# Loading, splitting and penalising in another order in the head of a graph attention kernel

**Profiler page.** How to read it: one execution, slowest core, us unless ns; L and a number is a source line. 1 busy time by engine, 2 the same in 40 slices (tenths; PEclk the granted TensorE clock), 3 DMA queues, 4 the chain that set the end, 5 groups by cost and what they waited for, 6 DMA issues and landing times.

```text
span 5028.6 us, 96097 instructions
## 1 busy us (share of the span) xinstructions
PE 4745.6 (94%) x37776; PEld 2110.2 (42%) x37776; DVE 3155.3 (63%) x10272; ACT 4281.7 (85%) x4689; POOL 906.7 (18%) x734
## 2 busy tenths in 40 slices
PE   5999999999999999999999999999999999999997
PEld 1344444444444444444444444444444444444443
DVE  4666666666566666666666666666666666666660
ACT  0788888888888898888888888888888888898888
POOL 4021112111211111111211121112111221111110
PEclk9999999999999999999999999999999999999999
DMA  5233323252323423323333252323432234222310
GB/s 127 57 96 85 85 55 87 70 112 55 81 68 89 86 68 73 83 70 86 83 72 75 63 114 55 83 64 78 100 81 57 72 93 94 62 71 68 81 31 3
DMA packets 162094, 381.56 MB, mean 76 GB/s; under 512 B 90392, under 2 KB 133400, under 8 KB 137640
## 3 DMA queue, kind: packets, MB, share of 16 engines
q1 hardware_dynamic: 161640, 375.40, 31.6%
HBM read 350.19 MB, written 25.15 MB: 75 GB/s over the span
## 4 chain that ended last, share of the span: by engine, by line
PE 74%; ACT 19%; issue 5%; DVE 1%; DMA 1%; SPq 1%; POOL 0%; POOLq 0%; DVEq 0%; ACTq 0%
PE sums_ps L652 22%; PE tile L636 20%; ACT tile L407 19%; PE tile L625 17%; PE row L606 12%; PE row L585 1%; DVE unread L470 1%; PE row L592 1%; PE row L663 1%; PE row L577 0%; DMA x_prep<-in_x 0%; DMA adj_in<-in_adj 0%; SPq L228 0%; PE row L615 0%; DMA q_sb<-qk_parts 0%
## 5 line engine op out<-in xcount | busy, mean ns | idle before, releaser
L470 DVE CUSTOM_DVE_ANT_0 unread<-row,pen 125x500 bf16<-125x500 f32 x4608 | 2868.5, 676 | 1408.5 <-PE row L606 1381.3
L407 ACT ACTIVATE tile<-tile 125x1000 f32<-125x1000 f32 x2304 | 2171.7, 986 | 725.3 <-PE tile L625 725.1
L415 ACT ACTIVATE probs<-tile 125x1000 f32<-125x1000 f32 x2304 | 2198.5, 1018 | 4.9 <-PE tile L636 4.8
L636 PE MATMUL tile<-diag,pen 128*128 128x125 bf16 x18432 | 1440.5, 220 | 207.8 <-ACT tile L407 151.2
L606 PE MATMUL row<-k_sb,q_sb 128*128 128x500 bf16 x4608 | 1489.4, 378 | 34.7 <-DVE block_max L470 17.7
L636 PEld LDWEIGHTS tile<-diag,pen 128*128 128x128 bf16 x18432 | 1047.9, 98 | 1059.0 <-ACT tile L407 996.6
L625 PE MATMUL tile<-q_sb,k_sb 128*128 128x500 bf16 x4608 | 1332.5, 376 | 0.3 <-ACT probs L415 0.3
L652 PE MATMUL sums_ps<-probs,v_sb 125*32 125x500 f32 x9216 | 1206.5, 596 | 0.2 <-ACT probs L415 0.2
L625 PEld LDWEIGHTS tile<-q_sb,k_sb 128*128 128x128 bf16 x4608 | 362.7, 97 | 1114.5 <-ACT probs L415 844.3
L340 POOL TENSOR_SCALAR pen<-adj_in 125x3000 bf16<-125x3000 f32 x192 | 516.6, 2691 | 1618.1 <-PE tile L636 1424.4
L606 PEld LDWEIGHTS row<-k_sb,q_sb 128*128 128x128 bf16 x4608 | 451.3, 98 | 449.7 <-DVE block_max L470 62.7
(11 more groups left out here) (42 smaller groups left out, 671.7 us busy)
## 6 DMA issues: line engine op xcount, KB each, us to landing
adj_in<-in_adj SPq DMA_DIRECT2D x192, 1312.5 KB
adj_in<-in_adj SPq DMA_DIRECT2D x192, 152.3 KB
k_sb<-qk_parts SPq DMA_DIRECT2D x256, 93.8 KB, 5.3
qk_parts<-parts SPq DMA_DIRECT2D x144, 125.0 KB
q_sb<-qk_parts SPq DMA_DIRECT2D x96, 187.5 KB, 3.3
x_prep<-in_x SPq DMA_DIRECT2D x48, 125.0 KB
q_sb<-qk_parts SPq DMA_DIRECT2D x48, 125.0 KB, 3.5
x_in<-in_x SPq DMA_DIRECT2D x48, 125.0 KB
```

Of the source, the lines that this page charges most:

```text
L407: act.activation(tile_ps[t % 2][0:ROWS, :, 0:SPAN], tile_ps[t % 2][0:ROWS, :, 0:SPAN], ACT.Prelu, scale=1.0 / SLOPE, alpha=SLOPE).then_inc ...
L415: act.activation(probs[0:ROWS, quad % 2, 2 * half:2 * half + 2, :], tile_ps[t % 2][0:ROWS, :, 0:SPAN], ACT.Exp, scale=SLOPE / ATT ** 0.5). ...
L470: dve.tensor_tensor_reduce(out=unread[:, n % RING, :], in0=row_ps[n % RING][0:ROWS, 0:SPAN], in1=pen[0:ROWS, chunk % 2, r, g * SPAN:(g + 1 ...
L636: last = pe.matmul(tile_ps[half][:, e, r * ROWS:(r + 1) * ROWS], pen[:, chunk % 2, r, t * ROWS:t * ROWS + WIDE], diag[:, chunk % 2, r, 2 * ...
```

**Old kernel.**

- time, median of 3 runs: 5029.08 us (5027.65 to 5029.89)
- the profiled execution's own time: 5030.39 us
- its span in the profile: 5028.6 us
- TensorE matmul / ScalarE / VectorE / GpSimd busy: 4745.6 / 4281.7 / 3155.3 / 906.7 us
- granted TensorE clock, mean: 0.998 of full speed
- DMA traffic: 381.56 MB, mean 76 GB/s

**Reference program.**

```
# x: (8, 3000, 64) fp32, adj: (8, 3000, 3000) fp32 of 0 and 1; 4 heads, OUT = ATT = 16
feats   = einsum('bnf,hfo->bhno', x, kernel)               # values
f_self  = einsum('bnf,hfd->hbnd', x, attention_kernel)     # queries
f_other = einsum('bnf,hfd->hbdn', x, attention_kernel_2)   # keys
masked  = adj * einsum('hbnd,hbdm->hbnm', f_self, f_other)
masked  = where(masked >= 0, masked, 0.2 * masked) / sqrt(16)
masked  = masked + where(adj == 0, -1e9, 0)
attn    = softmax(masked) * where(adj == 0, 0, 1)
y       = relu(einsum('bhnm,bhmo->bhno', attn, feats) + bias)
out     = layernorm(x + y)                                 # over the 64 features, eps 1e-5
```

**Patch.** All 6 node loads of the first graph are issued at the start, into the idle second value buffer (`x_first`), and the turned nodes stay in the idle `probs` buffer (`xT_first`). The values of the first graph are computed after all queries and keys. The second value buffer is zeroed later, once the nodes in it have been read. The adjacency blocks 0 and 1 are issued before the first part store; their penalties are made after the splits 2 and 4, and the constant rows of the penalty buffer are set before the first split. A head's keys are loaded by 3 DMAs with a repeated source instead of 8. The bias and `x_in` loads come after the adjacency blocks 4 and 5.

```
@@ -20,8 +20,6 @@
...
 EPS = 1e-5
-Q_PART = (0, 1, 2, 0, 1, 2, 0, 1)
-K_PART = (0, 0, 0, 1, 1, 1, 2, 2)
 VW = 32
...
@@ -88,6 +86,10 @@
...
 
+        x_first = v_sb[:, 1, :, :, :].rearrange("p h t c -> p (h t c)")[:, 0:TILES * F].rearrange(
+            "p (t f) -> p t f", f=F)
+        xT_first = probs[0:F, :, :, :].rearrange("p a h n -> p (a h n)")
+
         tile_ps = [ctx.enter_context(nc.psum_tensor(f"tile{i}", [128, 2, 512], fp32)) for i in range(2)]
...
@@ -98,6 +100,7 @@
...
         pads_made = sem("pads_made")
+        x_first_loaded = [sem(f"x_first_loaded{s}") for s in range(STEPS)]
         x_prep_loaded = [sem(f"x_prep_loaded{a}") for a in range(2)]
...
@@ -157,6 +160,7 @@
...
                 yield "Q", 0, s
+            for s in range(STEPS):
                 yield "V", 0, s
...
@@ -184,7 +188,7 @@
...
                 k = b * STEPS + s
-                if k >= 2:
+                if k >= STEPS + 2:
                     sp.wait_ge(row_filled, SLOT["X", (k - 2) // STEPS, (k - 2) % STEPS] + 1)
...
@@ -223,9 +227,10 @@
...
                     sp.wait_ge(tile_scores, (b - 1) * CHUNKS * TILES * 2)
-                for g in range(8):
-                    first = ((b * 2 + 1) * HEADS + h) * HEAD_ROWS + K_PART[g] * ATT
-                    sp.dma_start(k_sb[g * ATT:(g + 1) * ATT, b % 2, h, 0:N], qk_rows[first:first + ATT, :]
+                for part, lo, copies in ((0, 0, 3), (1, 48, 3), (2, 96, 2)):
+                    first = ((b * 2 + 1) * HEADS + h) * HEAD_ROWS + part * ATT
+                    sp.dma_start(k_sb[lo:lo + copies * ATT, b % 2, h, 0:N],
+                                 qk_rows[first:first + ATT, :].unsqueeze(0).broadcast_to([copies, ATT, N])
                                  ).then_inc(k_loaded[b % 2][h], 16)
...
@@ -251,34 +256,35 @@
...
 
-            load_step(0, 0)
+            def load_first(s):
+                sp.dma_start(x_first[:, BLOCKS * s:BLOCKS * s + BLOCKS, :],
+                             x_rows[s * SPAN:(s + 1) * SPAN, :].rearrange("(t p) f -> p t f", p=ROWS)
+                             ).then_inc(x_first_loaded[s], 16)
+
+            load_first(0)
             sp.dma_start(w_qk[:, 0:64].rearrange("f (h d) -> f h d", h=HEADS),
...
                          w_other.rearrange("h f d -> f h d")).then_inc(const_loaded, 16)
-            load_step(0, 1)
+            for s in range(1, STEPS):
+                load_first(s)
             sp.dma_start(w_v[:, :].rearrange("f (h d) -> f h d", h=HEADS),
                          w_feat.rearrange("h f d -> f h d")).then_inc(const_loaded, 16)
+            load_adj(0)
+            load_adj(1)
             for s in range(STEPS):
-                if s + 2 < STEPS:
-                    load_step(0, s + 2)
                 store_parts(0, s)
-                if s == 2:
-                    load_adj(0)
-                    load_adj(1)
             parts_all_stored(0)
...
                 load_k(0, h)
-            for i in range(2, 4):
+            for i in range(2, 6):
                 load_adj(i)
+            load_x(0)
             for r in range(BLOCKS):
...
                              ).then_inc(bias_loaded, 16)
-            load_x(0)
-            for i in range(4, 6):
-                load_adj(i)
             move_shift(0)
...
@@ -315,9 +321,13 @@
...
                                base=0, pattern=[[-1, 128]], channel_multiplier=1).then_inc(const_made, 1)
-            pool.memset(v_sb[:, :, :, :, :], 0.0).then_inc(values_made, 1)
-            pool.wait_ge(values_made, 1)
-            pool.memset(v_sb[:, :, :, :, OUT:OUT + 1], 1.0).then_inc(values_made, 1)
+
+            def make_values(a, made):
+                pool.memset(v_sb[:, a, :, :, :], 0.0).then_inc(values_made, 1)
+                pool.wait_ge(values_made, made + 1)
+                pool.memset(v_sb[:, a, :, :, OUT:OUT + 1], 1.0).then_inc(values_made, 1)
+
+            make_values(0, 0)
             pool.memset(pen[:, :, :, N:PAD], 0.0).then_inc(pads_made, 1)
...
@@ -369,15 +379,20 @@
...
 
+            pool.wait_ge(pads_made, 3)
+            pool.wait_ge(values_made, 2)
+            pool.memset(pen[96:128, 0, :, 0:N], 1.0).then_inc(pads_made, 1)
+            pool.wait_ge(pads_made, 4)
             for s in range(STEPS):
                 split(0, s)
-            pool.wait_ge(pads_made, 3)
-            pool.wait_ge(prep_third, STEPS)
-            pool.memset(pen[96:128, 0, :, 0:N], 1.0).then_inc(pads_made, 1)
-            pool.wait_ge(pads_made, 4)
-            for i in range(BLOCKS):
+                if s in (2, 4):
+                    penalty(s // 2 - 1)
+            for i in range(2, BLOCKS):
                 penalty(i)
             pool.wait_ge(pen_ready, BLOCKS)
+            pool.wait_ge(row_filled, SLOT["X", 0, STEPS - 1] + 1)
+            make_values(1, 2)
+            pool.wait_ge(values_made, 4)
             pool.memset(pen[96:128, 1, :, 0:N], 1.0).then_inc(pads_made, 1)
...
@@ -438,7 +453,8 @@
...
                 dve.wait_ge(row_filled, n + 1)
-                dve.tensor_copy(xT[:, (b * STEPS + s) % 2, :], row_ps[n % RING][0:F, 0:SPAN]).then_inc(row_emptied, 1)
+                dve.tensor_copy(xT_first[:, s * SPAN:(s + 1) * SPAN] if b == 0 else xT[:, s % 2, :],
+                                row_ps[n % RING][0:F, 0:SPAN]).then_inc(row_emptied, 1)
 
...
@@ -455,6 +471,8 @@
...
                 dve.wait_ge(row_filled, n + 1)
+                if b == 1 and s == 0:
+                    dve.wait_ge(values_made, 4)
                 if b >= 2:
...
@@ -527,11 +545,12 @@
...
             visit_nodes(0, 0)
-            dve.wait_ge(values_made, 2)
             for s in range(STEPS):
...
                 visit_parts(0, s)
+            dve.wait_ge(values_made, 2)
+            for s in range(STEPS):
                 visit_values(0, s)
...
@@ -570,11 +589,15 @@
...
                 n, k = SLOT["X", b, s], b * STEPS + s
-                alone(pe, x_prep_loaded[k % 2], (k // 2 + 1) * 16)
+                if b == 0:
+                    alone(pe, x_first_loaded[s], 16)
+                else:
+                    alone(pe, x_prep_loaded[k % 2], (k // 2 + 1 - STEPS // 2) * 16)
                 if n >= RING:
...
                 for t in range(BLOCKS):
-                    last = pe.transpose(row_ps[n % RING][0:F, t * ROWS:(t + 1) * ROWS], x_prep[:, k % 2, t, :],
+                    last = pe.transpose(row_ps[n % RING][0:F, t * ROWS:(t + 1) * ROWS],
+                                        x_first[:, BLOCKS * s + t, :] if b == 0 else x_prep[:, k % 2, t, :],
                                         ident[0:ROWS, 0:ROWS])
...
@@ -582,15 +605,17 @@
...
                 pe.wait_ge(row_emptied, SLOT["X", b, s] + 1)
-                pe.matmul(row_ps[n % RING][:, 0:SPAN], w_qk[:, :], xT[:, k % 2, :], start=True, stop=True
-                          ).then_inc(row_filled, 1)
+                pe.matmul(row_ps[n % RING][:, 0:SPAN], w_qk[:, :],
+                          xT_first[:, s * SPAN:(s + 1) * SPAN] if b == 0 else xT[:, k % 2, :],
+                          start=True, stop=True).then_inc(row_filled, 1)
 
...
                     last = pe.matmul(row_ps[n % RING][0:ROWS, t * 64:(t + 1) * 64],
-                                     xT[:, k % 2, t * ROWS:(t + 1) * ROWS], w_v[:, :], start=True, stop=True)
+                                     xT_first[:, (BLOCKS * s + t) * ROWS:(BLOCKS * s + t + 1) * ROWS] if b == 0
+                                     else xT[:, k % 2, t * ROWS:(t + 1) * ROWS], w_v[:, :], start=True, stop=True)
                 last.then_inc(row_filled, 1)
...
@@ -601,7 +626,7 @@
...
                     if chunk % CHUNKS == 0:
-                        pe.wait_ge(k_loaded[b % 2][h], (b // 2 + 1) * 128)
+                        pe.wait_ge(k_loaded[b % 2][h], (b // 2 + 1) * 48)
                 ring_free(n)
...
```

**After the run.** The edit hardly moved the run time (+0.33%).

The changed kernel takes 5045.81 us (median of 7 runs, 5042.87 to 5049.93), the one before 5029.11 us in the same comparison (7 runs, 5027.65 to 5032.07). The ratio is 1.0033, 95% interval 1.0022 to 1.0045: slower by a third of a per cent, 16.7 us.

A forecast was written before the change was run, and what follows sets the result against it. The head's chain from node loads through stores, keys and penalty blocks to row maxima bounds the change: last store near 43.6 us, 35.9 us on to block 3 near 79, tiles 15 us earlier, hence 5014 us, range 5006 to 5021.

The forecast's parts named there:

- the bytes stay, so twelve key issues instead of thirty-two buy almost nothing: Head, last part store to block 3's landing: 35.9 us with full DMA engines, taken as almost unchanged by fewer key issues.
- the strongest way to the other side: Head: 48-row broadcast key loads below 180 GB/s, or stores trapped behind adjacency, give back 15 us; then about 5031 us.
- the store chain comes forward, and all behind block 3 keeps its distance: Head: last store near 43.6 us, 15 us earlier; block 3 near 79; tiles start 15 us earlier, steady part untouched.
- the start of the head: TensorE starts near 9 instead of 6.2 us; adjacency 0 and 1, issued near 6, land by 22; store 0 near 24.
- The 10.1 us memset before the first split: Head, GpSimd: penalty-row memset moves ahead of the first split and ends near 14.6 us; split 0 was at 11.5.
- The later clearing of the second value buffer: GpSimd: second value memset, 2.6 us, comes before chunk 1's penalties, which have some 40 us of slack.

**Why the prediction was wrong.**

**The main cause.** In the head of the kernel, after the last store of query and key parts, the keys are loaded and then the third and fourth blocks of the adjacency (blocks 2 and 3), and nearly all that follows waits for block 3; its penalty began at 113.1 us, where it had begun at 94.3. The changed kernel's three key loads a head read their source through a leading dimension of 3 or 2 copies, and such a load runs on 3 or 2 of the 16 DMA engines. In the trace of the changed kernel the DMA share falls from about 1.0 to 0.19 (3/16) while the keys load and to 0.13 (2/16) before the last adjacency block lands, at 76 and 52 GB/s; the packets in flight at one time are three, then two. With the eight loads of 16 rows put back and all else left changed, the kernel took 5017.7 us instead of 5045.8; with the three loads as the only edit of the original kernel it took 5057.7 us instead of 5028.8. Both ways they cost 28 to 29 us. With three loads of the same sizes but without the repeated dimension the share was 1.03 and the time 5014.8 us, so it is the shape of the access, not the count or the size. Nor is it that the same rows are read repeatedly: the eight loads read each row two or three times too, at a share of 1.06. The Trainium skill says this in "DMA: Bandwidth & Descriptors", section "Rules for kernel authors": an outermost dimension of c < 16, such as a leading zero-stride broadcast of c copies, confines the whole DMA to at most c engines. By that rule, the traces agree, with 0.19 and 0.13. That it is the lowest-numbered of the core's 16 engines, as the section "Why a DMA increments its semaphore by 16 and not by 1" has it, no row here shows.

**Why it cost more than the keys' own lateness.** Adjacency blocks 2 and 3 are issued behind the keys, and every DMA engine carries a part of them. An estimate from the sizes: two engines carry all of their loads' copies, 1.15 MB of keys each, and then their sixteenth of 3 MB of adjacency, 0.19 MB; at the measured 76 / 3 = 25 GB/s an engine that is 54 us. From the first key issue at 48.3 to block 3 at 113.1 are 64.8 us. Most of the rest may be the stretch from 80 to 95 us: there all sixteen engines were busy and moved 194 GB/s, 12 GB/s each, and if the two went at that pace too, they lost some 7 us more. Thirteen idle engines do not help, since a block is complete only when its slowest part has landed.

**The step that failed: "the bytes stay, so twelve key issues instead of thirty-two buy almost nothing".** The bytes did stay. But the 35.9 us between the last store and block 3 were priced by the bytes at full engines, and the change altered how many engines carry them: 66.3 us. The prediction did name key loads running below their rate as the strongest way to the other side, but it let them only give the 15 us back, for 5031 us, where they cost 28, and it gave a slower kernel 4%. It did not ask over how many engines a load with a repeated source is spread, and that decided the result.

**The step that held: the store chain comes forward, and all behind block 3 keeps its distance.** The last store moved from 58.4 to 46.8 us, 11.6 us against the 15 forecast. From the start of block 3's penalty to the end of the span the profiles have 5028.6 - 94.3 = 4934.3 us before, 5047.7 - 113.1 = 4934.6 after, and 5014.8 - 81.9 = 4932.9 with eight loads; the other three experiments have 4930.6 to 4931.3. So, to within some 4 us that stay unexplained, the change of the time is the change of that one moment: of the 16.7 us lost, about 11 are won by the new order (5017.7 against 5028.8 us with the key loads undone) and 28 are lost by the loads.

**The mis-sized term: the start of the head.** This is the 3.2 us by which the last store came later than the 43.6 us forecast. TensorE was to start at 9 us and started at 12.23. The value weights, which TensorE waits for, are issued behind five node loads; the five issues took 6.09 us, the last three 2.05, 1.31 and 1.41 us, where the first two node loads of the kernel before had taken 0.37 and 0.50 us. The weights went out at 8.73 and landed at 12.15 us, and the first split began at 17.6 us instead of the forecast 14.6. But the same issues also put the first adjacency block off, from the forecast 6 us to 10.04, and the first part store queued behind the adjacency: it landed at 26.8 us instead of 24, 5.96 us after its last issue, where the last store needed 3.05. From there to the end of the last split took 15.7 us against 15.2 forecast. So the 2.8 us by which the first store was late are most of the 3.2 us; how much of them is TensorE's start and how much the adjacency's is open. The node loads, too, are on few engines: while they run the DMA share is 0.36, with five to seven packets in flight for most of the time.

```profile
4.00:8.00 4.00, 0.00 (x0) 0.00 (x0) 0.00 (x0) 4.00 (x22) 3.89 (x6) 1.00 0.36 82
```

That this is why their issues take so long is likely from what the key loads did, but was not tested. Issuing the value weights ahead of the node loads was not tried.

**What did not matter.** The 10.1 us memset before the first split ended at 14.8 us, before TensorE and VectorE had given GpSimd anything to split. The later clearing of the second value buffer did not delay the loop, which keeps its distance to block 3. In the seven later graphs the three loads still run on few engines (a DMA share of 0.19 while the second graph's keys load), but work covers them: with eight loads in the first graph only the kernel took 5017.7 us, the same as with eight in all graphs.

**What to carry to other kernels.**

Price a load by bytes and by the number of DMA engines that it runs on: look for the slowest dimension of both access patterns before folding copies into one DMA with a repeated source, and read the DMA share, where k/16 tells k. The rate does not fall as far as the number of engines: three engines moved 76 GB/s of keys, 25 each, where sixteen had moved 180, 11 each, so the loss was 2.4 times and not 5.3. A load on few engines also holds up every full-width load that is issued behind it, so in an uncovered head it costs more than its own time, while under a long loop it can be free. When a change carries an independent good half, run it without the other half: here the reordering alone was worth 11 us.

**What the runs showed of the hardware.**

The issue of a DMA is not constant. The first seven narrow key loads took 0.6 to 0.8 us each, and from the eighth on SyncE was held 8.57 and then about 3.4 us for each. With the same number and size of loads but no repeat, all twelve took 5.78 us. So a slow transfer shows itself as time of the issuing queue. An estimate fits: a copy of 16 rows is 96 KB, and at 25 GB/s an engine needs 3.8 us for it.

TensorE ran at the lower of its two levels, 1.2 GHz, through the head in every profile, but for a few us in one, though the granted clock in the windows is given as 1.00 there. The durations of one and the same matmul show it (count, then shortest, median and longest duration in ns, first and last start). For the rows' scores (bf16), in the head of the kernel before and of the changed kernel, and in the loop of the changed kernel; then for queries and keys (fp32), in the head and in the loop of the changed kernel:

```profile
L606 PE MATMUL row<-k_sb,q_sb x54: 574/598/603, 97.8 to 129.5; 128*128 128x500 bf16 x54
L631 PE MATMUL row<-k_sb,q_sb x28: 575/599/602, 113.2 to 129.4; 128*128 128x500 bf16 x28
L631 PE MATMUL row<-k_sb,q_sb x4392: 372/373/385, 300.1 to 4924.1; 128*128 128x500 bf16 x200
...
L608 PE MATMUL row<-probs,w_qk x12: 1037/1102/1200, 14.0 to 32.6; 64*128 64x500 f32 x12
L608 PE MATMUL row<-xT,w_qk x84: 579/579/683, 264.8 to 4134.2; 64*128 64x500 f32 x84
```

The trace's first record of the clock stands at 155.7 us in the kernel before and at 175.5 in the changed one, just after the loop has begun, and ahead of it the windows fall back on 1.00. That the lower level is what the 598 ns mean is shown by the changed kernel with eight key loads everywhere, the one profile whose records begin in the head: full speed from 60.1 us, after eight matmuls in a row, 0.50 from 63.5 and full speed again from 142.0, in the loop. Its matmuls at the full level and at the lower one, and its windows:

```profile
L631 PE MATMUL row<-k_sb,q_sb x5: 385/385/386, 60.8 to 63.2; 128*128 128x500 bf16 x5
L631 PE MATMUL row<-k_sb,q_sb x31: 575/599/603, 111.7 to 129.6; 128*128 128x500 bf16 x31
...
63.00:65.00 2.00, 1.58 (x3) 0.31 (x3) 1.35 (x6) 0.00 (x0) 0.00 (x0) 0.63 1.04 177
...
140.00:150.00 10.00, 9.86 (x71) 4.13 (x70) 5.94 (x19) 8.37 (x10) 2.69 (x1) 0.90 1.02 255
```

So its mean clock of 0.991 beside 0.998 and 0.999 elsewhere does not mean a slower head. A faster clock would hardly shorten the row maxima either: while the matmul took 385 ns, from 60.8 to 63.2 us, TensorE waited 0.21 us before each for VectorE, and one still started only every 0.60 us. In the six preparation steps it costs about 0.5 us for each of the twelve fp32 matmuls (1102 against 579 ns); how much of that reaches the last store was not measured.
